# Random-feature attention and a routed FFN on one core: the feature matmuls of a sweep slot put inside the next slot's product

## The chip, the cores and the metric

One core of a Trainium2 chip runs the whole program. The metric is the device time of one execution in microseconds (us); lower is better. Every matrix product is done in three passes over operands that are split into a high and a low part, so that the result has the accuracy of float32.

## What is computed

The reference, cut to what matters here. The change touches only the attention layer, and in it the steps from the projections to the stored features:

```python
x = x + layernorm(attention(layernorm(x)))     # x: 4096 tokens x 1024
x = x + layernorm(routed_ffn(layernorm(x)))    # top half of the tokens, 1024 -> 4096 -> 1024

def attention(h):
    q, k, v = h @ Wq.T + bq, h @ Wk.T + bk, h @ Wv.T + bv      # 16 / 8 / 8 heads of 64
    q, k = rope(q), rope(k)
    qp, kp = features(q), features(k)                          # per head
    out = einsum(qp, einsum(kp, v))                            # per token, over its own heads
    return out @ Wo.T + bo

def features(x):
    x = x / max(norm(x), 1e-6)
    p = x @ R.T
    return concat([sin(p), cos(p)]) / sqrt(64)
```

## The kernel before, in words

The attention phase makes two sweeps over the 4096 tokens, in 8 blocks of 512 tokens, each block in 8 **slots**. There are 128 slots (`ALL`), 64 to a sweep (`SWEEP`). A slot g holds one **product** on TensorE (line 1157): 8 groups (`KT`, one per 128 input columns) of 3 matmuls each, into one of three PSUM banks `p_mm`. In the first sweep four slots of a block make the four tiles of K (g%8 = 0 to 3) and four make V (g%8 = 4 to 7; in the very first block V comes ahead of K). The second sweep makes the eight tiles of Q of each block.

Every engine runs its own list of slots, in order, and nothing overtakes anything on an engine:

- **TensorE** (`slot`, `product`, `norms`, `transposes`, `unit`): the product of slot g; then, in the slot behind a full batch of four tiles (g%8 = 4 in the first sweep), the four small matmuls of `norms` (line 1167: sums of squares per head); in the first sweep, at even slots, the eight **transposes** (line 1123) of the next block's normalised token tile; then the **feature matmuls** `unit` (line 1176 for K, line 1180 for Q) of a tile that was made two slots or more earlier. A unit multiplies the rotated tile `p_stacked` by the random matrix `p_feat_w`, in float32, into one of two banks `p_pair_ps`. `unit(e)` waits for the rope of its tile and for the drain of unit e-2.
- **ScalarE**, slot g, in this order: start the loads of weight pieces; `square` of the product of slot g-1 (line 1014); `drain` (line 1024), which copies the units that TensorE issued in its slot g-1 out of `p_pair_ps`; `root` (line 1018: square root of the batch's sums, with a table load ahead of it), in the slot behind the norms (g%8 = 5); the high part of weight pieces (line 1005); `high`, the high part of a transposed token tile (line 998); `sine` of older units (line 1028).
- **VectorE**, slot g: bias of a V product (line 806); `measure` of the next token tile (lines 780, 782); `rope` of the tile of slot g-1 (line 819, four instructions); `normalise` of the token tile (line 787), for which the transposes at the end of slot g wait; `fraction` of older units (lines 834, 836); `invert` (lines 827, 829: reciprocal of the root), in the slot behind the norms; the low part of weight pieces (line 800); `low` of a transposed tile (line 794), which the next block's products wait for.
- **GpSimd** scales older units by the spread reciprocals (line 724); **SyncE** issues the stores and loads, each behind a wait for its producer, among them the reciprocals' way through memory (`norm_scratch`) back to all rows (`p_spread`).

`rope(n)` also waits until the units of tile n-3 are done, since there are three buffers `p_stacked`. The weights are loaded in pieces; the first product of the second sweep (slot 64) waits for the low parts of all eight pieces of its half (line 800). After slot 127 come the scores and contexts of each token (`m_att_ps` line 1213, `m_ctx_ps` line 1228), then the routed FFN, which takes most of the rest of the span and is not touched. The table `units_at(g)` says which units TensorE issues in slot g: from slot 10 on, one unit, e = g-2; in slots 6 to 9 two each.

Of the kernel before, what the change touches and what calls it, by code (L numbers as in the profile page):

```python
# [25 lines left out]
def split_passes(hi_a, lo_a, hi_b, lo_b):  # L26

    return ((hi_a, hi_b), (hi_a, lo_b), (lo_a, hi_b))
# [196 lines left out]
def attention_phase(nc, x, w_qkv_t, b_qk, identity, head_sums, cos_t, sin_t, features, phase, v_bias, w_o_t, own_token, o_bias,  # L225
# [10 lines left out]
    KT = width // P  # L236
# [5 lines left out]
    ALL = 2 * SWEEP  # L242
# [34 lines left out]
    with ExitStack() as ctx:  # L277
# [148 lines left out]
        def tile_of(g):  # L426

            if SWEEP <= g < ALL:
                return A_TILES + g - SWEEP
            if K_TILES <= g < SLOTS:  # L430
                return g - K_TILES
            if SLOTS <= g < SWEEP and g % SLOTS < K_TILES:
                return g // SLOTS * K_TILES + g % SLOTS
            return None

        def v_of(g):

            if 0 <= g < TILES:
                return g
            if SLOTS <= g < SWEEP and g % SLOTS >= K_TILES:  # L440
                return g // SLOTS * TILES + g % SLOTS - K_TILES
            return None
# [4 lines left out]
        def place_of(bb):  # L447

            return bb if bb < blocks else 2 * blocks - 1 - bb
# [8 lines left out]
        def column_of(n):  # L458
            return Q_TILES + n % K_TILES if n < A_TILES else (n - A_TILES) % Q_TILES

        def tile_of_unit(e):
            return e // 2 if e < A_UNITS else A_TILES + e - A_UNITS
# [5 lines left out]
        def units_at(g):  # L468

            if 0 <= g - K_TILES - UNIT_LAG < K_TILES:  # L470
                n = g - K_TILES - UNIT_LAG
                return (2 * n, 2 * n + 1)
            return (g - UNIT_LAG,) if SLOTS + UNIT_LAG <= g < ALL + UNIT_LAG else ()

        def front_at(g):

            if 0 <= g < SLOTS - 1:
                return g + 1
            if SLOTS <= g < SWEEP - SLOTS and g % 2 == 0:
                return (g // SLOTS + 1) * TILES + g % SLOTS // 2  # L480
            return None
# [5 lines left out]
        def batch_at(g):  # L487

            n = tile_of(g - 1)
            return n // BATCH if n is not None and n % BATCH == BATCH - 1 else None  # L490
# [626 lines left out]
        def _(pe):  # L1117
            def transposes(n):
                pe.wait_ge(normed, n + 1)
                if n:  # L1120
                    pe.wait_ge(lo_done, n)
                for k in range(KT):
                    last = nc.tensor.transpose(turn[k * 2 // KT][:, k % (KT // 2), :], xt[n % 2][:, k * P:(k + 1) * P], ident[:])
                last.then_inc(turned, 1)

            def product(g):
                bank, v = mm[g % MM_BANKS], v_of(g)
                bk, s = g // SLOTS, g % SLOTS
                if g < SWEEP:
                    pe.wait_ge(lo_done, v + 1 if g < TILES else TILES * (bk + 1))  # L1130
                    whi, wlo = region_a if v is None else region_b
                else:
                    if s == 0 and bk >= blocks + 2:
                        pe.wait_ge(h_loaded, 32 * KT * (bk - blocks - 1))
                    whi, wlo = region_a if s < TILES else region_b
                hh, hl = h_hi[place_of(bk) % 2], h_lo[place_of(bk) % 2]
                if g >= MM_BANKS:
                    if tile_of(g - MM_BANKS) is not None:
                        pe.wait_ge(roped, tile_of(g - MM_BANKS) + 1)
                    else:  # L1140
                        pe.wait_ge(v_added, v_of(g - MM_BANKS) + 1)
                needs = {K_TILES: 2 * KT, SWEEP: 3 * KT, SWEEP + TILES: 4 * KT}
                if g in needs:
                    pe.wait_ge(w_lo_done, needs[g])
                for k in range(KT):
                    if g == 0:
                        pe.wait_ge(w_lo_done, k + 1)
                    if k == KT // 2 and g < TILES - 1:
                        transposes(g + 1)
                    if v is None:  # L1150
                        c = slice(column_of(tile_of(g)) % TILES * P, (column_of(tile_of(g)) % TILES + 1) * P)
                        terms = split_passes(whi[:, k, c], wlo[:, k, c], hh[:, k, :], hl[:, k, :])
                    else:
                        c = slice(v % TILES * P, (v % TILES + 1) * P)
                        terms = split_passes(hh[:, k, c], hl[:, k, c], whi[:, k, :], wlo[:, k, :])
                    for t, (a, b) in enumerate(terms):
                        last = nc.tensor.matmul(bank[:], a, b, start=(k == 0 and t == 0), stop=(k == KT - 1 and t == 2))  # L1157
                last.then_inc(mm_done, 1)

            def norms(q):  # L1160

                pe.wait_ge(squared, BATCH * (q + 1))
                if q:
                    pe.wait_ge(rooted, q)
                for j in range(BATCH):
                    strip = norm_ps[j * STRIP:(j + 1) * STRIP, :]
                    last = nc.tensor.matmul(strip, sums[:], squares[j][:], start=True, stop=True)
                last.then_inc(norm_done, 1)

            def unit(e):  # L1170
                n = tile_of_unit(e)
                pe.wait_ge(roped, n + 1)
                if e >= 2:
                    pe.wait_ge(drained, e - 1)
                if e < A_UNITS:
                    nc.tensor.matmul(pair_ps[e % 2][:], feat_w[:], stacked[n % STACKS][e % 2][:], start=True, stop=True).then_inc(p_done, 1)
                else:
                    for j in range(2):
                        rows = slice(j * HEAD, (j + 1) * HEAD)
                        last = nc.tensor.matmul(pair_ps[e % 2][rows, :], feat_w[:, rows], stacked[n % STACKS][j][:], start=True, stop=True)  # L1180
                    last.then_inc(p_done, 1)

            def slot(g):
                if g < ALL:
                    product(g)
                if g == TILES - 1:
                    pe.wait_ge(consts_in, 16 * 5)
                if batch_at(g) is not None:
                    norms(batch_at(g))
                if g >= TILES - 1 and front_at(g) is not None:  # L1190
                    transposes(front_at(g))
                for e in units_at(g):
                    unit(e)
                if g == FIRST_SCORES:
                    scores_of(0)
                if g == ALL - 1:
                    context_of(0)

            def scores_of(t):

                bk, first = t // TILES, t % TILES * P
                if t:
                    pe.wait_ge(masked, t)
                if t % TILES == 0:
                    pe.wait_ge(block_in[bk % 2], 16 * BLOCK_DMAS * (bk // 2 + 1))
                pe.wait_ge(k_laid, t + 1)
                for n in range(PER_TILE):
                    for c in range(SUBS):
                        m = SUBS * n + c
                        tok = slice(first + m * SUB, first + (m + 1) * SUB)  # L1210
                        for r in range(2):
                            half = slice(r * HEAD, (r + 1) * HEAD)
                            last = nc.tensor.matmul(att_ps[r][c * HEAD:(c + 1) * HEAD, n * HEAD:(n + 1) * HEAD],
                                                    kf[t % 2][half, m, :, :], qf[bk % 2][half, :, tok], start=True, stop=True)
                last.then_inc(att_done, 1)
# [47 lines left out]
            for g in range(ALL):  # L1263
                slot(g)
            slot(ALL)
            for t in range(1, tiles + 1):
                if t < tiles:
                    scores_of(t)
                if t == 1:
                    slot(ALL + 1)  # L1270
                output(t - 1, 0)
                if t < tiles:
                    context_of(t)
                output(t - 1, 1)
                if t == LISTING:
                    sure_route.list_part(pe, 0, route_list)
# [665 lines left out]
```

## Time and profile before

| | us |
|---|---|
| three runs, median (lowest to highest) | 2901.27 (2899.89 to 2904.7) |
| the profiled execution, its own time | 2903.08 |
| its span | 2901.3 |
| TensorE busy, share of the span | 2785.6, 96% |
| VectorE busy, share | 1695.3, 58% |
| ScalarE busy, share | 844.1, 29% |
| GpSimd busy, share | 443.7, 15% |
| the two sweeps (first product to last) | from 12.7 to 926.8 |

Times in the rows below are us from the start of the span. A line of the timeline has the start, the duration, the engine, the line of the kernel, the operation, what it writes and reads, how many instructions were merged into it, and in brackets how long the engine sat idle ahead of it and who ended that. Matmul ends are modelled, so two successive matmuls overlap in the rows: what a matmul costs is read from one start to the next. PEclk is the clock that TensorE was granted, as a share of the full one.

### The profile page before, as it was taken

The numbers are of one execution on the slowest core, as the hardware profiler recorded it, in microseconds if no ns is written. First come the engines' busy times: TensorE is split into PE (matmuls) and PEld (weight loads), VectorE is DVE, ScalarE is ACT, GpSimd is POOL, SyncE is SP. The second block draws the span as 40 slices with busy tenths as digits, with TensorE's granted clock in tenths as the row PEclk, the third lists the DMA queues.
The fourth block names the chain that finished last, engine by engine and source line by source line (L and its number), as shares of the span: only waits on it lengthen the run. The fifth ranks groups of instructions, "written<-read, shape, count | busy, mean of one in ns | idle before, by whom it ended". The sixth has DMA issues, their size and how long they took to land.

```text
span 2901.3 us, 41429 instructions
## 1 busy us (share of the span) xinstructions
PE 2785.6 (96%) x15924; PEld 2185.1 (75%) x15924; DVE 1695.3 (58%) x2502; ACT 844.1 (29%) x1114; POOL 443.7 (15%) x490
## 2 busy tenths in 40 slices
PE   7999999999999899999699999999979999999997
PEld 6777777666666688887578878888867888888885
DVE  6787877777777666679444444444454444444444
ACT  3333334334335332332322212121133212212212
POOL 0222222111211333333400010000021000000002
PEclk9999999999999899999799999999989999999998
DMA  6566534454546777674421121111143111111113
GB/s 222 183 218 228 203 125 151 131 162 153 175 155 181 205 181 190 166 170 114 152 79 51 51 73 52 51 51 43 51 116 95 51 44 51 51 43 51 51 44 58
DMA packets 224709, 335.07 MB, mean 115 GB/s; under 512 B 51569, under 2 KB 117745, under 8 KB 224561
## 3 DMA queue, kind: packets, MB, share of 16 engines
q1 hardware_dynamic: 212144, 298.42, 34.5%
q0 software_dynamic: 7232, 25.19, 3.4%
q10 hardware_dynamic: 5184, 9.44, 1.0%
q8 instruction: 99, 1.62, 0.2%
q14 instruction: 50, 0.40, 0.0%
HBM read 240.28 MB, written 92.70 MB: 115 GB/s over the span
## 4 chain that ended last, share of the span: by engine, by line
issue 24%; PE 23%; DMA 2%; POOL 1%; ACT 1%; DVE 1%; SPq 0%; ACTq 0%; POOLq 0%; DVEq 0%
PE f_h_ps L1808 12%; PE f_o_ps L1830 11%; DMA f_raw<-in_w 1%; POOL out_x L1486 1%; DMA f_rows<-out_x,chosen 1%; DVE f_w_lo L1547 0%; ACT f_w_hi L1668 0%; POOL f_rstd L1468 0%; ACT f_act_out L1677 0%; PE f_h_ps L1769 0%; DVE f_acc L1559 0%; ACT f_acc L1655 0%; ACT f_acc L1650 0%; ACT f_h_hi L1680 0%; POOL f_shift L1470 0%
## 5 line engine op out<-in xcount | busy, mean ns | idle before, releaser
L1559 DVE TENSOR_TENSOR f_acc<-f_o_ps,f_acc 128x512 f32<-128x512 f32 x512 | 345.5, 688 | 230.3 <-PE f_o_ps L1830 229.6
L1830 PE MATMUL f_o_ps<-f_w_hi,f_h_hi 128*128 128x512 f32 x1024 | 400.9, 391 | 12.0 <-DVE f_acc L1559 10.4
L1808 PE MATMUL f_h_ps<-f_xt_hi,f_w_hi 128*128 128x512 f32 x1024 | 401.7, 392 | 3.7 <-DVE f_xt_lo L1565 3.7
L1830 PE MATMUL f_o_ps<-f_w_hi,f_h_lo 128*128 128x512 f32 x1024 | 400.1, 391 | 0.0
L1830 PE MATMUL f_o_ps<-f_w_lo,f_h_hi 128*128 128x512 f32 x1024 | 400.0, 391 | 0.0
L1808 PE MATMUL f_h_ps<-f_xt_lo,f_w_hi 128*128 128x512 f32 x1024 | 399.1, 390 | 0.0
L1808 PE MATMUL f_h_ps<-f_xt_hi,f_w_lo 128*128 128x512 f32 x1024 | 399.0, 390 | 0.0
L1668 ACT ACTIVATE f_w_hi<-f_raw 128x1024 fp32r<-128x1024 f32 x128 | 135.3, 1057 | 882.6 <-DMA f_raw<-in_w 882.4
L819 DVE SCALAR_TENSOR_TENSOR p_stacked<-p_mm,p_bias,p_cs 64x512 f32<-64x512 f32 x384 | 287.8, 749 | 137.1 <-ACT p_squares L1014 86.8
L1547 DVE TENSOR_TENSOR f_w_lo<-f_raw,f_w_hi 128x1024 fp32r<-128x1024 f32 x128 | 156.3, 1221 | 336.8 <-ACT f_w_hi L1668 336.8
L724 POOL TENSOR_TENSOR p_stage<-p_stage,p_spread 128x512 f32<-128x512 f32 x128 | 168.8, 1324 | 506.2 <-DMA p_spread<-norm_scratch 500.8
L1830 PEld LDWEIGHTS f_o_ps<-f_w_hi,f_h_hi 128*128 128x128 f32 x1024 | 193.3, 189 | 54.2 <-DVE f_acc L1559 11.6
L1808 PEld LDWEIGHTS f_h_ps<-f_xt_hi,f_w_hi 128*128 128x128 f32 x1024 | 192.7, 188 | 43.7 <-DVE f_xt_lo L1565 4.5
L1830 PEld LDWEIGHTS f_o_ps<-f_w_hi,f_h_lo 128*128 128x128 f32 x1024 | 193.1, 189 | 40.5
L1830 PEld LDWEIGHTS f_o_ps<-f_w_lo,f_h_hi 128*128 128x128 f32 x1024 | 193.2, 189 | 40.0
L1808 PEld LDWEIGHTS f_h_ps<-f_xt_hi,f_w_lo 128*128 128x128 f32 x1024 | 192.7, 188 | 40.6
L1808 PEld LDWEIGHTS f_h_ps<-f_xt_lo,f_w_hi 128*128 128x128 f32 x1024 | 192.8, 188 | 39.2
L1157 PE MATMUL p_mm<-p_h_hi,region_a_hi 128*128 128x512 f32 x512 | 218.2, 426 | 1.5 <-DVE region_a_lo L800 1.5
L1552 DVE TENSOR_TENSOR f_h_lo<-f_act_out,f_h_hi 128x512 fp32r<-128x512 f32 x128 | 88.6, 692 | 223.0 <-ACT f_h_hi L1680 222.0
L1157 PE MATMUL p_mm<-p_h_lo,region_a_hi 128*128 128x512 f32 x512 | 202.4, 395 | 0.0
L1157 PE MATMUL p_mm<-p_h_hi,region_a_lo 128*128 128x512 f32 x512 | 202.2, 395 | 0.0
L1464 POOL TENSOR_SCALAR f_var_eps<-f_moments 128x1 f32<-128x1 f32 x16 | 4.0, 251 | 1075.7 <-DVE f_moments L1542 1075.1
(242 smaller groups left out, 4498.8 us busy)
## 6 DMA issues: line engine op xcount, KB each, us to landing
f_raw<-in_w SPq DMA_DIRECT2D x128, 512.0 KB, 3.6
p_spread<-norm_scratch SPq DMA_DIRECT2D x256, 128.0 KB, 3.8
feat_scratch<-p_stage SPq DMA_DIRECT2D x128, 256.0 KB, 3.0
p_xt<-in_x SPq DMA_DIRECT2D x32, 512.0 KB, 4.0
m_kraw<-feat_scratch SPq DMA_DIRECT2D x32, 512.0 KB, 8.0
m_qf<-feat_scratch SPq DMA_DIRECT2D x32, 512.0 KB, 5.5
m_xr<-in_x SPq DMA_DIRECT2D x32, 512.0 KB, 7.8
out_x<-m_xr SPq DMA_DIRECT2D x32, 512.0 KB, 4.5
```

Of the source, the lines that this page charges most:

```text
L724: nc.gpsimd.tensor_tensor(stage[e % STAGES][:], stage[e % STAGES][:], spread[e % SPREADS][:], ALU.mult).then_inc(scaled, 1)
L819: last = nc.vector.scalar_tensor_tensor(out=stacked[n % STACKS][j][c * HEAD:(c + 1) * HEAD, :], in0=mm[g % MM_BANKS][rows, :], scalar=bias ...
L1157: last = nc.tensor.matmul(bank[:], a, b, start=(k == 0 and t == 0), stop=(k == KT - 1 and t == 2))
L1464: nc.gpsimd.tensor_scalar(var_eps[:], moments[b][:, 1:2], LN_EPS, None, ALU.add).then_inc(scaled, 1)
L1486: pool.indirect_dma_start(out=out, out_offset=bass.IndirectOffsetOnAxis(ap=chosen[:, e:e + 1], axis=0), in_=acc[:, i, :], in_offset=None, ...
L1547: nc.vector.tensor_tensor(lo, src, hi.bitcast(F32), ALU.subtract).then_inc(piece_l, 1)
L1552: nc.vector.tensor_tensor(h_lo[q % 2][:, f, :], act_out[f][:], h_hi[q % 2][:, f, :].bitcast(F32), ALU.subtract).then_inc(h_l, 1)
L1559: nc.vector.tensor_tensor(acc[at], o_ps[j % O_BANKS][:], acc[at], ALU.add).then_inc(added, 1)
L1668: nc.scalar.activation(hi, src, ACT.Copy).then_inc(piece_h, 1)
L1808: last = nc.tensor.matmul(h_ps[b][f][:], a, w, start=(k == 0 and t == 0), stop=(k == KT - 1 and t == 2))
L1830: last = nc.tensor.matmul(o_ps[j % O_BANKS][:], a, b, start=(f == 0 and t == 0), stop=(f == FT - 1 and t == 2))
```

## The change

TensorE's list alone is reordered; no instruction is added or taken away. The units of slot g used to be issued at the slot's end, behind its product, norms and transposes. Now they are issued within the product of slot g+1, between its fourth and its fifth group of three matmuls. The units of slots 127, 128 and 129 stay where they were, since no later product takes them; slot 127 so has one unit within its product and one behind it.

```diff
@@ product(g)
                 for k in range(KT):
+                    if k == KT // 2:
+                        for e in units_at(g - 1):
+                            unit(e)
                     if g == 0:
                         pe.wait_ge(w_lo_done, k + 1)
                     if k == KT // 2 and g < TILES - 1:
@@ slot(g)
                 if g >= TILES - 1 and front_at(g) is not None:
                     transposes(front_at(g))
-                for e in units_at(g):
-                    unit(e)
+                if g >= ALL - 1:
+                    unit(units_at(g)[0])
                 if g == FIRST_SCORES:
                     scores_of(0)
```

TensorE at the end of slot 28 of the first sweep and the start of slot 29, before (`p_norm_ps` are the norms, `p_turn` the transposes, `p_pair_ps` the unit, `p_mm` the products):

```order
L1157 MATMUL p_mm<-region_b_hi,p_h_lo 128x512
L1167 MATMUL p_norm_ps<-p_squares,p_sums 32x512 [waits p_rooted,p_squared]
L1167 MATMUL p_norm_ps<-p_squares,p_sums 32x512 x2
L1167 MATMUL p_norm_ps<-p_inverse,p_sums 32x512
L1123 MATMUL p_turn<-p_ident,p_xt 128x128 [waits p_lo_done,p_normed]
L1123 MATMUL p_turn<-p_ident,p_xt 128x128 x7
L1176 MATMUL p_pair_ps<-p_stacked,p_feat_w 128x512 [waits p_drained,p_roped]
L1157 MATMUL p_mm<-region_b_hi,p_h_hi 128x512 [waits p_roped,p_lo_done]
```

The unit of slot 28 stands between the transposes and the next product. The same place now, up to the start of slot 29's product:

```order
L1160 MATMUL p_mm<-region_b_hi,p_h_lo 128x512
L1170 MATMUL p_norm_ps<-p_squares,p_sums 32x512 [waits p_rooted,p_squared]
L1170 MATMUL p_norm_ps<-p_squares,p_sums 32x512 x2
L1170 MATMUL p_norm_ps<-p_inverse,p_sums 32x512
L1123 MATMUL p_turn<-p_ident,p_xt 128x128 [waits p_lo_done,p_normed]
L1123 MATMUL p_turn<-p_ident,p_xt 128x128 x7
L1160 MATMUL p_mm<-region_b_hi,p_h_hi 128x512 [waits p_roped,p_lo_done]
```

The unit has left the boundary. It now stands on TensorE behind the twelfth matmul of slot 29's product (line numbers are three higher than before):

```order
L1160 MATMUL p_mm<-region_b_hi,p_h_hi 128x512
L1160 MATMUL p_mm<-region_b_lo,p_h_hi 128x512
L1160 MATMUL p_mm<-region_b_hi,p_h_lo 128x512
L1179 MATMUL p_pair_ps<-p_stacked,p_feat_w 128x512 [waits p_drained,p_roped]
L1160 MATMUL p_mm<-region_b_hi,p_h_hi 128x512
```

So the copy of this unit, which ScalarE waits for in its slot 29, can start only in the middle of that slot. On TensorE at the end of slot 30 (no norms there), before:

```order
L1157 MATMUL p_mm<-region_b_hi,p_h_lo 128x512
L1123 MATMUL p_turn<-p_ident,p_xt 128x128 [waits p_lo_done,p_normed]
L1123 MATMUL p_turn<-p_ident,p_xt 128x128 x7
L1176 MATMUL p_pair_ps<-p_stacked,p_feat_w 128x512 [waits p_drained,p_roped]
L1157 MATMUL p_mm<-region_b_hi,p_h_hi 128x512 [waits p_v_added,p_lo_done]
```

Here the unit follows the transposes. The same place now, on TensorE:

```order
L1160 MATMUL p_mm<-region_b_hi,p_h_lo 128x512
L1123 MATMUL p_turn<-p_ident,p_xt 128x128 [waits p_lo_done,p_normed]
L1123 MATMUL p_turn<-p_ident,p_xt 128x128 x7
L1160 MATMUL p_mm<-region_b_hi,p_h_hi 128x512 [waits p_v_added,p_lo_done]
L1160 MATMUL p_mm<-region_b_lo,p_h_hi 128x512
```

The transposes and their wait for `p_normed` stand where they stood; the unit has gone into slot 31's product.

## Rows read from the trace of the kernel before

**Rows 1.** Windows: length, busy us per engine, PEclk, DMA; a stall's end, sweep two.

```profile
129.17:132.58 3.41, 2.76 (x11) 2.25 (x11) 3.38 (x3) 0.00 (x0) 3.13 (x3) 0.50 0.46 173
...
500.00:900.00 400.00, 400.00 (x1703) 264.84 (x1702) 294.47 (x372) 154.22 (x214) 72.91 (x57) 1.00 0.50 160
```

**Rows 2.** Waits of TensorE, first 500 us: total us, times, longest.

```profile
PE p_turn L1123 <- DVE p_xt L787: 16.6, 9, 8.3
```

**Rows 3.** Waits of VectorE, first 500 us.

```profile
DVE p_inverse L827 <- ACT p_inverse L1018: 10.6, 7, 3.6
...
DVE p_stacked L819 <- PE p_pair_ps L1176: 4.7, 6, 2.3
```

**Rows 4.** Timeline of TensorE, slots 28 to 31 of the first sweep.

```profile
222.79 1.02 PE L1176 MATMUL p_pair_ps<-p_stacked,p_feat_w 128*128 128x512 f32 x2
...
230.23 1.09 PE L1123 MATMUL p_turn<-p_ident,p_xt 128*128 128x128 f32 x8
231.16 1.02 PE L1176 MATMUL p_pair_ps<-p_stacked,p_feat_w 128*128 128x512 f32 x2
...
237.53 1.02 PE L1176 MATMUL p_pair_ps<-p_stacked,p_feat_w 128*128 128x512 f32 x2
237.99 0.79 PE L1157 MATMUL p_mm<-region_b_hi,p_h_hi 128*128 128x512 f32 x1
238.62 0.40 PE L1157 MATMUL p_mm<-region_b_lo,p_h_hi 128*128 128x512 f32 x1
...
244.64 1.09 PE L1123 MATMUL p_turn<-p_ident,p_xt 128*128 128x128 f32 x8 [0.57 <-DVE p_xt L787]
```

**Rows 5.** Timeline of ScalarE: drain and root of slot 29, drain of slot 31.

```profile
232.22 0.60 ACT L1024 ACTIVATE p_stage<-p_pair_ps 128x512 f32<-128x512 f32 x1 [7.16 <-PE p_pair_ps L1176]
...
234.13 0.60 ACT L1018 ACTIVATE p_inverse<-p_norm_ps 128x512 f32<-128x512 f32 x1
...
246.63 0.60 ACT L1024 ACTIVATE p_stage<-p_pair_ps 128x512 f32<-128x512 f32 x1 [6.83 <-PE p_pair_ps L1176]
```

**Rows 6.** Timeline of VectorE: slots 28 to 31.

```profile
223.94 3.04 DVE L819 SCALAR_TENSOR_TENSOR p_stacked<-p_mm,p_bias,p_cs 64x512 f32<-64x512 f32 x4 [0.47 <-PE p_pair_ps L1176]
227.02 0.81 DVE L787 TENSOR_SCALAR p_xt<-p_xt,p_moments,p_small 128x1024 f32<-128x1024 f32 x1
...
234.76 3.35 DVE L827 RECIPROCAL p_inverse<-p_inverse 128x512 f32<-128x512 f32 x1 [1.16 <-ACT p_inverse L1018]
...
242.81 1.77 DVE L787 TENSOR_SCALAR p_xt<-p_xt,p_moments,p_small 128x1024 f32<-128x1024 f32 x1 [1.00 <-POOL p_small L719]
...
248.29 1.28 DVE L794 TENSOR_TENSOR p_h_lo<-p_turn,p_h_hi 128x512 fp32r<-128x512 f32 x2
```

**Rows 7.** Timeline of TensorE: transposes inside a product (slot 2), transposes of slot 14.

```profile
37.31 1.09 PE L1123 MATMUL p_turn<-p_ident,p_xt 128*128 128x128 f32 x8 [1.28 <-DVE p_xt L787]
38.16 0.48 PE L1157 MATMUL p_mm<-region_b_hi,p_h_hi 128*128 128x512 f32 x1
...
129.82 1.97 PE L1123 MATMUL p_turn<-p_ident,p_xt 128*128 128x128 f32 x8 [2.82 <-DVE p_xt L787]
```

**Rows 8.** Timeline of GpSimd and of TensorE ahead of slot 64.

```profile
472.22 1.29 POOL L724 TENSOR_TENSOR p_stage<-p_stage,p_spread 128x512 f32<-128x512 f32 x1 [15.25 <-DMA p_spread<-norm_scratch]
...
477.18 0.47 PE L1157 MATMUL p_mm<-p_h_hi,region_a_hi 128*128 128x512 f32 x1 [1.53 <-DVE region_a_lo L800]
```

**Rows 9.** Timeline of TensorE: a unit of the second sweep and the matmuls behind it.

```profile
601.86 1.08 PE L1180 MATMUL p_pair_ps<-p_stacked,p_feat_w 128*64 128x512 f32 x4
602.87 0.50 PE L1157 MATMUL p_mm<-p_h_hi,region_a_hi 128*128 128x512 f32 x1
603.21 0.39 PE L1157 MATMUL p_mm<-p_h_lo,region_a_hi 128*128 128x512 f32 x1
```

**Rows 10.** Timeline of VectorE and TensorE: the end of the second sweep.

```profile
924.09 3.01 DVE L819 SCALAR_TENSOR_TENSOR p_stacked<-p_mm,p_bias,p_cs 64x512 f32<-64x512 f32 x4
...
927.77 1.16 PE L1228 MATMUL m_ctx_ps<-m_att,m_vg 64*64 64x64 f32 x64
```

## The prediction

> **What bounds the kernel now.** I read the windows first, to see which engine is full in the stage that the change touches, then the waits of that engine, then the timelines around its longest waits. In the second sweep TensorE is busy 400.00 of 400 us [rows 1]. There is no hole there that a better order could fill, so moving work inside TensorE's list can gain only what the move itself makes cheaper. In the first sweep the list of TensorE's waits has one entry that counts, the transposes waiting for the normalised token tile, 16.6 us in 9 [rows 2]. The timeline shows one of these: the transposes of slot 30 start at 244.64 after 0.57 us of idling for VectorE's `normalise` [rows 4]. So the question is what the change does to that chain. Going back from it: `normalise` runs at 242.81, and ahead of it VectorE has worked without a pause since its reciprocal at 234.76, but for 1.00 us in which GpSimd makes the token's scale. The reciprocal itself had idled 1.16 us for ScalarE's root [rows 6]; VectorE waits for that root 7 times in the first 500 us [rows 3]. The root runs at 234.13, behind its table load, and that comes behind the drain at 232.22, which had idled 7.16 us for the unit on TensorE [rows 5]. So this chain goes unit, drain, root, reciprocal, `normalise`, transposes, and the change delays its first link.
>
> **The unit's own cost.** A unit of the first sweep at 237.53 is followed by product matmuls at 237.99 and 238.62 [rows 4], 0.46 and 0.63 us on. From the unit at 231.16 to the one at 237.53 are 6.37 us: those two distances and 23 ordinary steps, so a step is 0.23. The unit so costs 0.46 + 0.63 - 0.23 = 0.86 us on TensorE, and it costs that within the product too, unless the place matters. For the place the nearest row is the transposes that stand inside a product in slot 2: the matmul behind them starts 0.85 after their start [rows 7], against 0.93 to the unit behind transposes at a slot's end (230.23 to 231.16) [rows 4]. I take no difference, 0 us for all 125 units that move. Bounds: 0.1 either way in the 60-odd units of the first sweep, 6 us. In the second sweep a unit has two halves of 64 columns, and the second product matmul starts 603.21 - 601.86 = 1.35 after it [rows 9] against 238.62 - 237.53 = 1.09 in the first, 0.26 more, as if switching the array's width cost something. The Trainium skill, "TensorE: Matmul & The Clock Gate", section "Architectural detail: the array is 16× 32×32, not 1× 128×128", says that TensorE's queue can pull a weight load ahead of matmuls in flight. By that rule the load behind a unit might be pulled forward more freely inside a product, where the next matmul has no wait of its own. The extra would then vanish; the trace shows no such case, and the result is the second rival below. I take 0.
>
> **A, the transposes of g%8 = 6.** Without a unit at the boundary, slot 29's product starts 0.85 after its transposes, 231.08, and twelve steps later, with 0.09 for the slower first one, the unit starts at 233.92. It stood at 231.16: 2.75 us later. Everything in the chain follows one for one. ScalarE runs in order, so table load and root wait behind the drain. VectorE was idle when the root came, so it has no slack to give, and behind the reciprocal it is its own bound. TensorE reaches the transposes when it did before, as the same units lie ahead of them. The delay of 0.75 (0.57 idle, and the tail of the last matmul) becomes 3.5. The same happens in slots 10, 14, 22, 30, 38, 46 and 54: 7 x 2.75 = 19.3 us. From below: 14 us, if slot 14, whose drain may be waiting for a store as well, and others give some back; from above 24.
>
> **B, the clock.** In slot 14 of before the same wait was already 2.82 us [rows 7]. There the granted clock went to 0.50, the lower of its two levels, over a stretch of 3.41 us with 2.76 of work in it [rows 1], and the transposes took 1.97 instead of 1.09. Work at half the clock loses half its time: 2.76 / 2 = 1.38 us. The 0.57 of slot 30 brought no such thing. The new stalls of 3.5 are nearer to slot 14's, so I price one fall for each of slots 10, 22, 30, 38, 46 and 54, and for slot 64 below: 7 x 1.38 = 9.7. Bounds: 0, and 12 if each such stretch is all work (3.41 / 2 = 1.7).
>
> **C, the first product of a block.** In slot 31 ScalarE's `high` stands behind the drain, and VectorE's `low` behind that; slot 32 needs it. With slot 31's product starting at s, the unit starts at s + 2.85, the drain 1.06 later (231.16 to 232.22), `low` 1.66 behind the drain (246.63 to 248.29), and it takes 1.28 [rows 4 to 6]: done at s + 6.85. The product with its unit ends at s + 0.09 + 24 x 0.23 + 0.86 = s + 6.46. The cover that this had before is gone by 0.4; 7 blocks: 3 us, between 0 and 7.
>
> **D, slot 64.** Its weight piece waits on VectorE behind a `fraction`, that on GpSimd, and GpSimd had idled 15.25 us for the spread reciprocals of the last batch; TensorE idled 1.53 [rows 8]. These reciprocals come 2.75 later: 2.75, between 0 and 4.
>
> **F, rope and the transposes of g%8 = 4.** `rope` at 223.94 had idled for the unit at 222.79, whose buffer it reuses [rows 4, 6] (6 such waits, [rows 3]). With the unit twelve steps later, 2.75, rope ends at 229.73 and `normalise` at 230.57, where the transposes started at 230.23: 0.4 us in each of 6 slots, 2.4. Between 0 and 6.
>
> **E, the way out.** At 927.77 the contexts start, 0.67 behind the rope that ends at 924.09 + 3.01 [rows 10]. The root of the last whole batch comes 2.75 later, and VectorE, which in the second sweep has a rope and a fraction to do while the root is made, may absorb about half: 1.3, a guess between 0 and 2.75. In the rest of the second sweep there are no transposes; a root that comes late moves VectorE by about as much, and TensorE needs that rope only two products later: 0. Loads and stores on SyncE and GpSimd's scaling sit behind the delayed sines and reciprocals, again a slot or more ahead of use, but for D.
>
> **Sum.** 19.3 + 9.7 + 3 + 2.75 + 2.4 + 1.3 = 38.5 us. The profiled execution took 2903.08 (span 2901.3), so it would take 2941.6; it lies 1.8 above the median of 2901.27, and from that median I get 2939.8.
>
> **Rivals.** First, **the delay is hidden**: the sweep's tail stages have room, the chain of A isn't the one that ends last, and 0 to 7 us remain (E, F and C), 2901 to 2908. For it: VectorE is only partly busy. Against it: VectorE is seen idle for that very root, and TensorE for that very tile. Second, on the other side, **the place is cheaper**: a unit inside a product loses the 0.26 of the width switch in 61 slots of the second sweep, 15.9 us. With the stalls of A to F that gives 2924. Without them, 2885, faster. It decides the sign only if A to F together are below 15.9. Against it: the extra comes with the two half-width tiles, and these stay. Third, **deeper stalls**: each fall of the clock pushes the next link so that a second one follows, or the block starts of C lose 1 us and more: another 15 to 20 us, 2957. Against it: the stalls are eight slots apart, with slack between.
>
> **How the numbers follow.** Forecast 2940, chance 0.74. Hidden 0.08 (most of it within the bound of no change). Cheaper place with stalls 0.06, without them 0.04. Deeper 0.08. The forecast's own range runs from about 2920 (A at 14, no fall of the clock, half of the rest) to 2952 (A at 24, B at 12, and C and F somewhat more). To reach 8 in 10, I take 2914 to 2952. A measurement of this kernel tells about 0.2%, 5.8 us, from no change. Faster 0.04, within it 0.05, slower 0.91.
>
> **What would show it.** In the new profile the wait of transposes for `normalise` should be about 35 us instead of 16.6, with seven single waits of 3 us and more at slots 10, 14, 22, 30, 38, 46 and 54. The reciprocal of slot 29 should start some 2.75 us later against the product, and half-clock stretches should stand at these stalls. First products of blocks should idle 0.4 behind `low`, and slot 64 some 4 us. Slots of the second sweep should keep their length. The prediction is wrong if the roots are not later, if those stalls stay below 1 us, or if a slot of the second sweep becomes shorter.

## The result and the profile after

The changed kernel takes 2945.93 us (median of 4 runs, 2944.22 to 2950.33), the kernel before 2900.58 beside it (2899.76 to 2904.7): a ratio of 1.0158, 95% interval 1.0145 to 1.0171, or 45 us slower. The forecast was 2940.0 with a range of 2914 to 2952. The profiled execution took 2950.33, its span is 2948.5.

The link that the prediction followed is seen first in TensorE's waits of the first 542 us, which are the same stretch of work as the first 500 us before (columns: us waited in total, times, longest):

```profile
PE p_turn L1123 <- DVE p_xt L787: 34.9, 16, 7.8
PE p_mm L1160 <- DVE region_a_lo L800: 5.6, 1, 5.6
PE p_mm L1160 <- DVE p_h_lo L794: 4.1, 8, 2.5
```

The transposes wait 34.9 us for the normalised tile instead of 16.6 [rows 2]; the longest, 7.8, is the start of the program, as before. The wait for `region_a_lo` is slot 64 (1.53 before, [rows 8]). Seven of the eight waits for `p_h_lo` are new. VectorE's waits in the same stretch:

```profile
DVE p_inverse L827 <- ACT p_inverse L1018: 25.1, 7, 4.4
...
DVE p_stacked L819 <- PE p_pair_ps L1179: 18.2, 7, 4.9
```

Before, these were 10.6 and 4.7 [rows 3]: the reciprocal waits for the root, and rope waits for the unit, each about 2 us longer a time. The timeline shows the chain in slots 29 and 30, on ScalarE, VectorE and TensorE one after the other (start, duration, engine, line; idle time and its releaser in brackets):

```profile
246.24 0.60 ACT L1024 ACTIVATE p_stage<-p_pair_ps 128x512 f32<-128x512 f32 x1 [7.59 <-PE p_pair_ps L1179]
246.85 1.28 ACT L1018 ACT_TABLE_LOAD   x1
248.15 0.60 ACT L1018 ACTIVATE p_inverse<-p_norm_ps 128x512 f32<-128x512 f32 x1
...
248.78 3.35 DVE L827 RECIPROCAL p_inverse<-p_inverse 128x512 f32<-128x512 f32 x1 [3.29 <-ACT p_inverse L1018]
...
256.82 1.74 DVE L787 TENSOR_SCALAR p_xt<-p_xt,p_moments,p_small 128x1024 f32<-128x1024 f32 x1 [1.00 <-POOL p_small L719]
```

```profile
245.18 1.02 PE L1179 MATMUL p_pair_ps<-p_stacked,p_feat_w 128*128 128x512 f32 x2
...
258.62 1.97 PE L1123 MATMUL p_turn<-p_ident,p_xt 128*128 128x128 f32 x8 [3.29 <-DVE p_xt L787]
260.24 0.78 PE L1160 MATMUL p_mm<-region_b_hi,p_h_hi 128*128 128x512 f32 x1
260.82 0.63 PE L1160 MATMUL p_mm<-region_b_lo,p_h_hi 128*128 128x512 f32 x1
261.24 0.63 PE L1160 MATMUL p_mm<-region_b_hi,p_h_lo 128*128 128x512 f32 x1
```

Drain, root, reciprocal, `normalise`, transposes stand in that order as before [rows 4 to 6], each directly behind the one ahead of it, and the first now waits for a unit in the middle of slot 29. TensorE idles 3.29 us where it idled 0.57. What follows runs at half speed: the transposes take 1.97 instead of 1.09, and the product's matmuls start 0.42 us apart (260.82 to 261.24), not 0.23. The windows around it and in the second sweep show the granted clock (columns as in [rows 1], PEclk third from the end):

```profile
257.79:264.62 6.83, 6.00 (x18) 5.08 (x19) 4.50 (x6) 0.00 (x0) 1.66 (x2) 0.50 0.51 181
548.00:948.00 400.00, 400.00 (x1697) 261.80 (x1695) 296.20 (x366) 153.12 (x214) 75.32 (x56) 1.00 0.49 159
```

At 0.50 the engine runs at its lower level, 1.2 GHz, for 6.83 us. In the second sweep it is full at 2.4 GHz as before, yet the starts below fall back there too: busy is not the same as quick.

Where the time went is read best from the start of each slot's product, taken from the two timelines, in us:

```
slot      22      30      32      63      64      65      67      68     124
before 181.25  237.99  252.39  468.73  477.18  483.31  496.87  503.67  898.47
after  187.00  248.80  269.11  501.28  513.42  521.65  534.57  542.87  940.37
later    5.75   10.81   16.72   32.55   36.24   38.34   37.70   39.21   41.90
```

Around each of slots 22, 30, 38, 46 and 54 it loses 4.5 to 6 us, at 63 to 65 almost 6, at slot 68 another 1.5, and then 2.7 us in small pieces up to slot 124. Between 65 and 67 it makes up 0.64: in the kernel before, the unit at the end of slot 66 waited for its rope, and that slot took 7.10 us where such slots take 6.80. That 0.3 is gained; the rest is the longer unit of the second sweep, which the changed kernel runs a slot later.

### The profile page after: what moved, and what is told of

It is laid out like the page before. It is cut to its first block, busy times and chain, and to the rows that moved or that the text cites. A ratio compares the mean times of both kernels' runs of the same rounds, so it can differ in the third digit from the quotient of the medians.

```text
span 2948.5 us, 41429 instructions
## 1 busy us (share of the span) xinstructions
PE 2803.9 (95%) x15924; PEld 2193.4 (74%) x15924; DVE 1701.0 (58%) x2502; ACT 842.1 (29%) x1114; POOL 447.9 (15%) x490
## 4 chain that ended last, share of the span: by engine, by line
issue 23%; PE 22%; DMA 2%; POOL 1%; ACT 1%; DVE 1%; SPq 0%; ACTq 0%; POOLq 0%; DVEq 0%
PE f_h_ps L1811 11%; PE f_o_ps L1833 11%; DMA f_raw<-in_w 1%; POOL out_x L1489 1%; DMA f_rows<-out_x,chosen 0%; DVE f_w_lo L1550 0%; ACT f_w_hi L1671 0%; POOL f_rstd L1471 0%; ACT f_act_out L1680 0%; PE f_h_ps L1772 0%; DVE f_acc L1562 0%; ACT f_acc L1658 0%; ACT f_acc L1653 0%; ACT f_h_hi L1683 0%; POOL f_shift L1473 0%
## 5 line engine op out<-in xcount | busy, mean ns | idle before, releaser
L1024 ACT ACTIVATE p_stage<-p_pair_ps 128x512 f32<-128x512 f32 x128 | 76.7, 599 | 442.7 <-PE p_pair_ps L1179 272.9
```

The source lines that it names most:

```text
L1024: nc.scalar.activation(stage[e % STAGES][:], pair_ps[e % 2][:], ACT.Copy).then_inc(drained, 1)
```

## Experiments

Times of the first four are to be held against the 2899.21 us that the kernel before took beside them (17 runs), those of the last four against 2899.9 (31 runs).

**The root ahead of the drains.** ScalarE's slot of the changed kernel, with the link from the drain to the root cut:

```diff
+                if batch_at(g - 1) is not None:
+                    root(batch_at(g - 1))
                 for e in units_at(g - 1):
                     drain(e)
-                if batch_at(g - 1) is not None:
-                    root(batch_at(g - 1))
```

> The changed kernel, with ScalarE's root put ahead of its drain in every slot; nothing else differs. Theory (the chain unit, drain, root, reciprocal, normalise, transposes): the root no longer waits for the unit, so the seven stalls of transposes at g%8 = 6, 3.05 to 3.46 us each with the change, fall to 0.7 or less, no clock falls at them, and slot 64 waits some 2 us instead of 5.8. What is left over the kernel before: 0.4 us at each of 7 block starts, 0.4 in each of 6 slots g%8 = 4, some 3 us in the second sweep. About 2906 (2900 to 2914). Rival (the place inside the product itself costs TensorE time, or the clock falls for another reason): root order changes nothing, 2940 to 2946.

Measured: 2909.34 us (2908.93 to 2913.59), ratio 1.0032 [1.0019, 1.0044]. Of 45 us some 35 are gone by changing the order of two instructions on ScalarE. Waits of TensorE, from 20 to 542 us:

```profile
PE p_turn L1123 <- DVE p_xt L787: 7.7, 9, 3.2
PE p_mm L1160 <- DVE region_a_lo L800: 4.1, 1, 4.1
PE p_mm L1160 <- DVE p_h_lo L794: 1.5, 7, 0.2
PE p_mm L1160 <- DVE region_b_lo L800: 1.3, 1, 1.3
```

And ScalarE and TensorE in slots 29 and 30:

```profile
233.01 0.60 ACT L1018 ACTIVATE p_inverse<-p_norm_ps 128x512 f32<-128x512 f32 x1 [1.28 <-PE p_norm_ps L1170]
238.01 0.60 ACT L1024 ACTIVATE p_stage<-p_pair_ps 128x512 f32<-128x512 f32 x1 [4.40 <-PE p_pair_ps L1179]
...
246.71 0.40 PE L1160 MATMUL p_mm<-region_b_hi,p_h_lo 128*128 128x512 f32 x1
246.94 1.04 PE L1123 MATMUL p_turn<-p_ident,p_xt 128*128 128x128 f32 x8
```

The root now waits for the norms alone and is 5 us ahead of the drain; the transposes of slot 30 follow 0.23 behind the last matmul, without a wait. The unit stands as late as in the changed kernel. So the drain in ScalarE's queue is what makes a late unit dear. Slots 10, 22, 30, 38, 46 and 54 are free of stalls and of half-clock stretches. Slot 14, expected to fall to 0.7 like the others, kept a stall of 3.4 us; slot 64 kept a wait of 4.1 where some 2 was expected, and slot 68 one of 1.3. Behind both 14 and 64 the clock fell for 6.83 us. The time came out 3 us above the expected 2906.

**The second sweep alone.** The units stand within the next product only from slot 65 on:

```diff
-                    if k == KT // 2:
+                    if k == KT // 2 and g > SWEEP:
...
+                if g < SWEEP:
+                    for e in units_at(g):
+                        unit(e)
```

> Only the units of slots 64 and later are moved into the next product; those of the first sweep stay behind their own slot. Theory: there are no transposes in the second sweep, so what remains is the creep of 0.19 us per four slots that the two traces show behind the norms, 3 us in all, and up to 1.5 us at slot 68: 2902 to 2906. Rival (a unit is cheaper inside a product, since a weight load can be pulled ahead there): 0.26 us less for each of 61 units, 2885.

Measured: 2903.16 us (2898.32 to 2907.3), ratio 1.0012 [1.0002, 1.0022]. But for the 0.3 us of slot 66 the move gains nothing in the second sweep; from slot 68 to slot 127 this kernel falls 3.07 us behind, 0.19 in every four slots. TensorE around the norms and the next unit shows how:

```profile
536.61 0.39 PE L1160 MATMUL p_mm<-p_h_hi,region_a_lo 128*128 128x512 f32 x1
536.93 0.63 PE L1170 MATMUL p_norm_ps<-p_squares,p_sums 128*32 128x512 f32 x3
...
537.92 0.50 PE L1160 MATMUL p_mm<-p_h_hi,region_a_hi 128*128 128x512 f32 x1
538.26 0.40 PE L1160 MATMUL p_mm<-p_h_lo,region_a_hi 128*128 128x512 f32 x1
...
540.60 0.39 PE L1160 MATMUL p_mm<-p_h_hi,region_a_lo 128*128 128x512 f32 x1
540.91 1.08 PE L1183 MATMUL p_pair_ps<-p_stacked,p_feat_w 128*64 128x512 f32 x4
```

An ordinary step is 0.23. From the last 128-wide matmul into the norms (32 columns wide, "128*32") it is 0.32, from the first product matmul behind them to the second 0.34, and into the unit (64 wide) 0.31. So going into narrow matmuls and out of them costs 0.09 and 0.11. The type of the operands is not what costs on the way in: the first sweep's units are of the same type but 128 wide, and the step into one is an ordinary 0.24 (237.29 to 237.53 in the kernel before). Before, norms and unit stood together and shared one such pair in the slots with norms; now each has its own.

**The first sweep alone**, the reverse:

```diff
-                    if k == KT // 2:
+                    if k == KT // 2 and g <= SWEEP:
...
+                if g >= SWEEP:
+                    for e in units_at(g):
+                        unit(e)
```

> Only the units of the first sweep are moved; those of slots 64 and later stay behind their own slot. Theory: all seven stalls, their clock falls, block starts and slot 64 are there: 2901 + 40 = 2941 (2935 to 2945), and this and the second-sweep part add up to the whole change. Rival (the loss is spread over all units alike): about half of the change's loss, 2923.

Measured: 2939.01 us (2935.27 to 2944.55), ratio 1.0142 [1.0125, 1.0159]. All seven stalls are there (3.05 to 3.46 us), slot 64's too, and from slot 65 to 127 the distance to the kernel before stays at 37.11 us. The two halves of the change, 39.8 and 4.0 us by these runs, add up to nearly the whole (45).

**Behind the first group of the product** rather than the fourth:

```diff
-                    if k == KT // 2:
+                    if k == 1:
```

> The changed kernel, with the units behind the first of the eight groups of the next product instead of the fourth: three steps later than before instead of twelve. Theory: every link comes 3 x 0.23 = 0.7 us later instead of 2.75, so the transposes of g%8 = 6 stall 0.75 + 0.7 = 1.45 us (seven of them, 5 us more than before), block starts and g%8 = 4 have cover again, stalls this short bring no fall of the clock (that of slot 14 apart), and the second sweep keeps its 3 us: about 2910 (2904 to 2920). Rival (the place inside a product is what costs, wherever in it): 2940 to 2946.

Measured: 2909.41 us (2906.89 to 2912.83), ratio 1.0036 [1.0023, 1.0048]. The timeline at slot 30, and a window over slots 30 and 31:

```profile
241.49 0.40 PE L1160 MATMUL p_mm<-region_b_hi,p_h_lo 128*128 128x512 f32 x1
243.14 1.09 PE L1123 MATMUL p_turn<-p_ident,p_xt 128*128 128x128 f32 x8 [1.25 <-DVE p_xt L787]
```

```profile
235.35:250.40 15.05, 13.80 (x61) 10.52 (x60) 11.76 (x16) 4.29 (x8) 3.31 (x4) 1.00 0.50 178
```

The transposes come 1.65 behind the last matmul, 1.42 more than a step: 0.74 of before plus 0.68, three steps of 0.23. In the changed kernel it is 3.69, 3.46 more than a step: 2.72 longer than before, twelve steps. The stall follows the place one for one. After these shorter stalls the clock stays at 2.4 GHz: the window is granted 1.00 throughout. The waits of the block starts and of rope are gone too; slot 64's (3.7, and behind it 3.41 us at 0.50) and the 0.19 per four slots stay.

**All that others wait for ahead of the drains.** Like the first run, with `high_piece` and `high` moved as well:

```diff
                 if batch_at(g - 1) is not None:
                     root(batch_at(g - 1))
-                for e in units_at(g - 1):
-                    drain(e)
                 for i in pieces_at(g):
                     high_piece(i)
                 if split_at(g) is not None:
                     high(split_at(g))
+                for e in units_at(g - 1):
+                    drain(e)
```

> The changed kernel with the batch's root, the weight pieces' high parts and the unit of the activations' high part all ahead of the drains in ScalarE's slot (the run before moved the root alone). If the waits of 0.39 us at the seven block starts and the 1.5 us at slot 68 are ScalarE's pieces standing behind drains that now start late, they go too: 2909.3 less 7 x 0.39 less 1.5, about 2905 (2903 to 2908). If these pieces are late for another reason (their weights, VectorE), both stay and the time stays at 2909.

Measured: 2907.17 us (2901.68 to 2911.05), ratio 1.0020 [1.0009, 1.0032]. TensorE's waits from 20 to 542 us:

```profile
PE p_turn L1123 <- DVE p_xt L787: 7.6, 9, 3.1
PE p_mm L1160 <- DVE region_a_lo L800: 4.1, 1, 4.1
```

The seven waits for `p_h_lo` and the one for `region_b_lo` are gone: they too were drains standing ahead. Slot 64's is not, so the drains' place on ScalarE is not all of its cause. VectorE in slots 60 and 61 shows what else holds it:

```profile
452.04 3.04 DVE L819 SCALAR_TENSOR_TENSOR p_stacked<-p_mm,p_bias,p_cs 64x512 f32<-64x512 f32 x4 [4.93 <-PE p_pair_ps L1179]
...
459.86 3.35 DVE L827 RECIPROCAL p_inverse<-p_inverse 128x512 f32<-128x512 f32 x1
```

The rope of slot 60 waits for the unit in the middle of that slot's product, the link of F, and from there VectorE works without a pause up to the batch's reciprocal. So the late unit reaches slot 64 by VectorE's queue as well. That is read from the trace; no run cut this link.

**The root first, in the kernel before:** the same edit as in the first run, without the change.

> The kernel before, with the root ahead of the drains in ScalarE's slot. If its own five stalls of 0.74 us and the one of 0.25 us ahead of the transposes are the drains of the slot's units standing ahead of the root, they vanish: 4 us less than before, about 2895 (2893 to 2898). The stall of 2.98 us at slot 14 should stay, since VectorE's reciprocal stands behind its own fractions there. Rival: the units' banks come free later by the root's length, and the units wait instead: 2899 or more.

Measured: 2894.27 us (2888.19 to 2899.83), ratio 0.9982 [0.9972, 0.9992]. Waits of TensorE from 20 to 542 us, and slot 30:

```profile
PE p_turn L1123 <- DVE p_xt L787: 4.3, 3, 1.8
PE p_mm L1157 <- DVE region_a_lo L800: 0.7, 1, 0.7
```

```profile
238.13 0.40 PE L1157 MATMUL p_mm<-region_b_hi,p_h_lo 128*128 128x512 f32 x1
238.37 1.04 PE L1123 MATMUL p_turn<-p_ident,p_xt 128*128 128x128 f32 x8
```

The kernel before paid a little of the same price: 0.74 us in each of five slots. Four of these stalls are gone, that of slot 22 is down to 0.29, and 0.85 is saved at slot 64. Slot 14's stall did not stay at 2.98 as expected: it is 1.99 in this profile, and no fall of the clock follows. It varies between profiles (see the end), so it is not counted as a gain of the root's place. This version is faster than both kernels.

**The second sweep alone, but beside the norms in the slots that have them.** As in the second run, except that one unit in four stays at the slot's end:

```diff
-                    if k == KT // 2:
+                    if k == KT // 2 and g > SWEEP and batch_at(g - 1) is None:
...
+                if g < SWEEP or batch_at(g) is not None:
+                    for e in units_at(g):
+                        unit(e)
```

> The kernel that moves the units in the second sweep only, except that in the slots with norms (one in four) the unit stays at the slot's end, right behind the norms. If the 0.19 us that every four slots of the second sweep cost is the array's change of width between norms and product and product and unit, which the move makes once more per batch, it vanishes (16 batches x 0.19 = 3.0 us): the offset to the kernel before stays constant over slots 68 to 127, and the time is about 2900 (2898 to 2902). If it is the standing of a 64-wide matmul inside a product, three quarters of it stay: 0.14 us per four slots, about 2902.

Measured: 2901.6 us (2896.82 to 2905.2), ratio 1.0004 [0.9994, 1.0014]. TensorE behind slot 76:

```profile
568.34 0.39 PE L1160 MATMUL p_mm<-p_h_hi,region_b_lo 128*128 128x512 f32 x1
568.66 0.63 PE L1170 MATMUL p_norm_ps<-p_squares,p_sums 128*32 128x512 f32 x3
...
569.66 1.08 PE L1183 MATMUL p_pair_ps<-p_stacked,p_feat_w 128*64 128x512 f32 x4
570.67 0.50 PE L1160 MATMUL p_mm<-p_h_hi,region_b_hi 128*128 128x512 f32 x1
571.01 0.40 PE L1160 MATMUL p_mm<-p_h_lo,region_b_hi 128*128 128x512 f32 x1
```

Norms and unit share one way in (0.32) and one way out (0.34) again, and every fourth product from slot 72 to slot 124 starts exactly 1.71 us later than in the kernel before: nothing more is lost. Three units in four still stand within a product, so it is not the place that costs, but the extra change of width. The times alone (2901.6 and 2903.16) are too close to tell; the slots do.

**All first, in the kernel before:** the fifth run's edit without the change.

> The kernel before, with the root, the weight pieces' high parts and the activations' high part all ahead of the drains. The kernel before has no wait at its block starts nor at slot 68 for these, so they have nothing more to give than the root alone: the same time as with the root first, about 2895 (2893 to 2898). If the drains, now last in the slot, come too late for the units behind them, it is slower than with the root alone.

Measured: 2896.63 us (2887.24 to 2897.52), ratio 0.9978 [0.9968, 0.9989]: no different in time from the root alone. The trace shows one gain, the last 0.7 us of slot 64's wait. With the same order on ScalarE in the changed kernel (fifth run) slot 64 waits 4.1; the late units are the only difference between the two.

## Why the prediction was right, and where not

The direction and the mechanism were right: unit, drain, root, reciprocal, `normalise`, transposes, shown by cutting the chain at one link and by cutting its delay to a quarter. The size came out at 45 us instead of 38.5, a sum of terms of which some were too large and more too small; that the range still holds it owes something to A's excess, which covers part of what was missed:

- **A**, 19.3 predicted: 16.9. Slots 22, 30, 38, 46 and 54 lost 2.72 us each, slot 10 lost 2.8. Slot 14 lost 0.47. "Everything in the chain follows one for one" failed there. In the kernel before, the root of that batch was not the last to come; VectorE's own fractions were, as its rows show:

```profile
118.55 0.60 ACT L1018 ACTIVATE p_inverse<-p_norm_ps 128x512 f32<-128x512 f32 x1
...
119.37 0.69 DVE L836 SCALAR_TENSOR_TENSOR p_stage<-p_spread,p_stage 128x512 f32<-128x512 f32 x1
119.98 3.35 DVE L827 RECIPROCAL p_inverse<-p_inverse 128x512 f32<-128x512 f32 x1
```

The root ended at 119.15, the reciprocal started 0.83 later with no idling. With the root first (first run) the stall of 3.4 us stays there, for the same reason.

- **B**, 9.7: about 12.6, worked out slot by slot from the table above and the rows between. From slot 30 to 32 the changed kernel fell 5.91 behind; 2.72 are the stall and 0.39 the block start, so 2.8 are the clock. The same for slots 22, 38, 46 and 54 gives 1.4 to 1.6, for slot 10 about 1.65, for slot 64 1.8, for slot 14 0.3 more than before. One fall per stall was right, but the price taken from slot 14 was the lowest of them; slots 30 and 64 had 6.83 us at the lower level where slot 14 of before had 3.41.
- **C**, 3: seven waits, 0.39 each by the slots' starts, 2.7. **F**, 2.4: the transposes of g%8 = 4 stand 0.39 later in six slots, 2.3. Both as predicted, and both gone when the unit stands behind the first group.
- **D**, 2.75: the stall at slot 64 grew from 2.08 to 5.77 behind the last matmul's step, 3.7. The chain is the one named, with GpSimd waiting 15.87 us for the spread reciprocals, but its links add up to more than the unit's own delay. The drain in slot 61 starts at 492.35 instead of 456.59, 35.76 later, where slot 63 starts 32.55 later: that is 3.2 of the 3.7, and the other 0.5 is added on the reciprocals' way through memory:

```profile
508.49 1.26 POOL L724 TENSOR_TENSOR p_stage<-p_stage,p_spread 128x512 f32<-128x512 f32 x1 [15.87 <-DMA p_spread<-norm_scratch]
...
513.42 0.77 PE L1160 MATMUL p_mm<-p_h_hi,region_a_hi 128*128 128x512 f32 x1 [5.61 <-DVE region_a_lo L800]
...
542.87 0.47 PE L1160 MATMUL p_mm<-p_h_hi,region_b_hi 128*128 128x512 f32 x1 [1.35 <-DVE region_b_lo L800]
```

With root, pieces and `high` all first the wait is still 4.1 us, and the trace of that run points to a second path, the rope that waits for the late unit and holds VectorE's queue ahead of the reciprocal. The prediction had one path to slot 64. In the changed kernel that one ends last, as VectorE still idles 1.72 us for the root there; the second shows only once the root is out of the way. No run cut the second path alone.

- **Missed: slot 68**, the last row above. "A slot or more ahead of use, but for D" was said of loads, stores and scaling; the weight piece that ScalarE makes behind the late drain is used at once there, 1.5 us. Moving the pieces ahead removes it.
- **Missed: the place in the second sweep**, taken at 0: 3.1 us, 0.19 for each of the 15 batches and a little at the scores. The prediction did suspect a switch of width behind a 64-wide unit, but took it to come and go with the unit. It overlooked that in the slots with norms the unit shared one switch with them, and that the move makes a second one there, one more per batch. The rival that a unit within a product would lose its 0.26 fell: in the changed kernel a unit within a product is followed by its second matmul 1.34 us on, against 1.35 [rows 9]:

```profile
553.83 1.08 PE L1183 MATMUL p_pair_ps<-p_stacked,p_feat_w 128*64 128x512 f32 x4
554.84 0.50 PE L1160 MATMUL p_mm<-p_h_hi,region_b_hi 128*128 128x512 f32 x1
555.17 0.40 PE L1160 MATMUL p_mm<-p_h_lo,region_b_hi 128*128 128x512 f32 x1
```

The forwarding of weight loads in the Trainium skill ("TensorE: Matmul & The Clock Gate", section "Architectural detail: the array is 16× 32×32, not 1× 128×128") took nothing off there.
- **E**, 1.3: about 0.5, the time that TensorE sat idle ahead of the contexts.

The stalls, the clock, C to F, slot 68 and the width come to 43.3 us by these slots (16.9 + 12.6 + 2.7 + 3.7 + 2.3 + 0.5 + 1.5 + 3.1), of 44.5 that the slots show between the first product and the contexts; with the 0.3 that slot 66 gained, 1.5 has no name. The span's further 3.3 us lie behind the start of the contexts, and the table of spans at the end says why they aren't the change's.

The rival of deeper stalls was partly seen (slot 30), but one slot doesn't make its 15 us. The hidden delay is refuted.

## What to carry to other kernels

Before an operation is moved later in one engine's list, look at the engine that takes its result: if that engine runs in order and has something urgent behind the taking, the delay is paid there, and moving the urgent instruction ahead (here the root ahead of the drain) can be worth more than the move. A stall of 3.5 us on TensorE cost 1.4 to 2.8 us more through the clock here, one of 1.4 us nothing more. Matmuls of another width than their neighbours are best kept together.

## What the runs showed of the hardware that was not expected

- A run of matmuls narrower than the array cost 0.09 us on the way in and 0.11 on the way out, whether there were four norms, one unit or both between.
- The stall at slot 14 is 2.98 us in the kernel before, 1.90 and 3.47 in two kernels with the same instructions up to there (the second sweep alone, without and with the norms' units left in place). After 1.90 the clock stayed at 2.4 GHz, after 2.98 and 3.47 it fell to 1.2. So one profile's figure for a stall that VectorE's queue sets can be off by half; why it varies wasn't tried.
- Ahead of slot 64 TensorE idled 2.24 us in the second run's kernel and 2.20 in the seventh's; the clock stayed at 2.4 GHz after the first and was at 1.2 for 3.41 us after the second. The length of a stall alone did not settle whether the clock fell.
- Between slot 127 and the end all kernels run the same instructions, but for the postponed last units and contexts, some 1.7 us in the changed kernel. There single profiled executions differ by several us from the kernel before (the span's distance to it, less that of slot 127):

```
                              at slot 127    span     rest
changed kernel                    42.27      47.2     +4.9
first sweep alone                 37.11      32.2     -4.9
root first                        11.88      10.5     -1.4
second sweep alone                 0.97       0.1     -0.9
root first, kernel before         -9.57      -7.0     +2.6
behind the first group             6.15       6.1     -0.1
all first                          7.11       6.3     -0.8
second sweep, beside norms         1.89       0.8     -1.1
all first, kernel before          -5.73      -5.7      0.0
```

Spans of single profiles so tell nothing below 5 us here. Medians of many runs do, and so does the growth of a distance within a stretch: where two kernels run the same list, it stays within 0.1 us over the whole second sweep. The distance itself still holds what the first slots brought by chance: of the -9.57, 2.0 arose in slot 0 and 2.3 at slot 14, and the medians differ by 5.6.
